# A transformer block on eight cores: own slots for attention operations, another order of the first transfers, more filler products, and operands 32 bytes on

**Trace summary.** One profiled execution on the slowest core, in us unless ns is written; L12 is line 12 of the kernel. 1 busy time (PEld: TensorE's weight loads), 2 busy tenths in 40 slices (PEclk: granted clock), 3 DMA queues, 4 the chain that ended last, 5 costly groups with the idle time before them and its releaser, 6 DMA issues.

```text
span 267.6 us, 4586 instructions; the slowest of 8 cores (264.6 to 267.6 us)
## 1 busy us (share of the span) xinstructions
PE 247.6 (93%) x1613; PEld 200.6 (75%) x1614; DVE 196.4 (73%) x349; ACT 167.1 (62%) x252; POOL 171.4 (64%) x162
## 2 busy tenths in 40 slices
PE   6239899799999999978999999999999999999995
PEld 2229898566655555553999999999999999999993
DVE  0276747857897679767899999999988898863432
ACT  1453594855565367844788777897778877564320
POOL 4334873410332104295299999999999999999440
PEclk9658999959999999999999999999999999999999
DMA  6981860300000000440441335442144410000002
GB/s 145 297 297 40 232 204 1 102 18 0 2 0 2 0 1 2 158 157 0 157 159 56 133 127 159 158 159 86 73 158 158 152 46 1 4 0 0 2 0 78
DMA packets 8502, 23.59 MB, mean 88 GB/s; under 512 B 2208, under 2 KB 2336, under 8 KB 8224
## 3 DMA queue, kind: packets, MB, share of 16 engines
q1 hardware_dynamic: 8336, 22.78, 25.6%
q10 hardware_dynamic: 144, 0.52, 0.9%
HBM read 22.77 MB, written 0.52 MB: 87 GB/s over the span
## 4 chain that ended last, share of the span: by engine, by line
PE 80%; DVE 6%; issue 4%; DMA 4%; POOL 2%; ACT 1%; POOLq 1%; SPq 0%; DVEq 0%
PE psum L958 41%; PE psum L1149 15%; PE psum L1058 7%; PE psum L1033 5%; PE psum L1013 5%; DMA x_keys<-in_x_keys 4%; PE psum L1002 2%; PE psum L975 1%; POOL dn_lo L530 1%; PE psum L1038 1%; PE psum L1086 1%; DVE stats L727 1%; PE psum L1076 1%; PE psum L968 1%; POOL rstd L494 1%
## 5 line engine op out<-in xcount | busy, mean ns | idle before, releaser
L530 POOL TENSOR_TENSOR gu_lo<-w,gu_hi 128x1024 fp32r<-128x1024 f32 x32 | 79.1, 2520 | 11.9 <-ACT gu_hi L648 11.9
L958 PE MATMUL psum<-q_stacks,gu_hi 128*128 128x256 f32 x512 | 71.8, 283 | 0.4 <-DVE q_stacks L898 0.4
L958 PEld LDWEIGHTS psum<-q_stacks,gu_hi 128*128 128x128 f32 x512 | 66.9, 191 | 2.3 <-DVE q_stacks L898 0.9
L648 ACT ACTIVATE gu_hi<-w 128x1024 fp32r<-128x1024 f32 x32 | 33.9, 1060 | 12.3 <-DVE w L852 11.4
L958 PE MATMUL psum<-q_stacks,gu_lo 128*128 128x256 f32 x256 | 41.1, 283 | 0.0
L530 POOL TENSOR_TENSOR dn_lo<-w,dn_hi 128x1024 fp32r<-128x1024 f32 x16 | 39.4, 2464 | 1.2 <-ACT dn_hi L648 1.2
L958 PEld LDWEIGHTS psum<-q_stacks,gu_lo 128*128 128x128 f32 x256 | 35.3, 192 | 0.0
L852 DVE TENSOR_TENSOR w<-values,psum 128x1024 f32<-128x1024 fp8e5 x28 | 34.0, 1213 | 0.5 <-ACT psum L642 0.5
L664 ACT ACTIVATE probs<-psum 128x512 f32<-128x512 f32 (+1 forms) x40 | 21.9, 551 | 16.4 <-PE psum L1033 10.1
L780 DVE CUSTOM_DVE_ANT_0 psum<-psum,mask_q 128x512 f32<-128x512 f32 x32 | 22.0, 701 | 6.9 <-PE psum L1013 6.5
L924 DVE SCALAR_TENSOR_TENSOR y_buf<-y_buf,psum 128x512 f32<-128x512 f32 x16 | 11.0, 688 | 20.4 <-ACT y_buf L710 20.4
(11 more groups left out here) (116 smaller groups left out, 454.8 us busy)
## 6 DMA issues: line engine op xcount, KB each, us to landing
codes<-in_codes SPq DMA_DIRECT2D x16, 768.0 KB, 4.6
gu_s<-in_gu_scales SPq DMA_DIRECT2D x16, 256.0 KB, 2.7
x_keys<-in_x_keys SPq DMA_DIRECT2D x8, 256.0 KB, 11.0
w_raw<-in_wq SPq DMA_DIRECT2D x1, 1024.0 KB, 13.5
wo_raw<-in_wo SPq DMA_DIRECT2D x1, 1024.0 KB, 6.2
w_raw<-in_wkv ACTq DMA_DIRECT2D x1, 512.0 KB, 6.7
x_own<-in_x_own SPq DMA_DIRECT2D x1, 512.0 KB, 10.4
out<-x_own SPq DMA_DIRECT2D x2, 256.0 KB, 2.0
```

Source lines behind the costliest of these rows:

```text
L530: pool.tensor_tensor(low_part_of(q, m), weight_slot(q, m)[:], f32(high_part(q, m)), ALU.subtract).then_inc(w_lo_part, 1)
L648: act.activation(high_part(q, m), weight_slot(q, m)[:], ACT.Copy).then_inc(w_hi_part, 1)
L958: mm = pe.matmul(dst, lhs(a, c), rhs(b, c), start=k == 0 and c == 0, stop=k == len(passes) - 1 and c == DC - 1)
```

**Starting point.**

| what | before |
|---|---|
| time, median of 3 (lowest to highest) | 270.62 us (270.48 to 275.45) |
| the profiled execution, its own time | 269.43 us |
| its span on the slowest core | 267.6 us |
| TensorE products busy | 247.6 us, 93% of the span |
| TensorE weight loads busy (they overlap the products) | 200.6 us, 75% |
| VectorE / GpSimd / ScalarE busy | 196.4 / 171.4 / 167.1 us |
| granted TensorE clock, 0 to 10, 10 to 20, 20 to 30 us | 0.93, 0.50, 0.89 |

**Task.**

```
x = x + attention(layernorm(x), wq, wk, wv, wo)     # rotary positions, causal softmax
h = layernorm(x)
Wg, Wu, Wd = LUT[codes] * scales                     # dequantised, 32 values a scale
x = x + (gelu_tanh(h @ Wg.T) * (h @ Wu.T)) @ Wd.T
```

**Modification.** It does five things. Every operation of stages B and C gets slots of its own in `AT` (the fixed lags go, and the slots of stage A change too); the row maximum and its reduction are separated from the piece's product. The transfer of the key and value weights moves from ScalarE's queue into SyncE's, behind key tiles 0 and 1; the rotary tables move behind key tiles 2 and 3 and are laid out on the host so that each partition reads one run of 2,560 bytes in place of ten of 256. The filler products at the start go from 10 to 17, and 5, 6 and 2 more stand behind the transposes of tiles 0, 1 and 2. A tile of 32 bytes a partition (`gap_a`, `gap_b`) in front of the buffers of stage A and of those of stages B to D moves all of them on. The second pool of free PSUM banks is opened at slot 26 in place of 17.

```diff
-START_B, AFTER_A = 13, 17
-LAG_PV, LAG_OUT_SB, LAG_OUT_PS, LAG_SCALED = 2, 2, 4, 5
-C_EARLY = (38, 40)
+GAP = 8
+AFTER_A = 26
...
-    "xt": (0, 0, 0, 0, 1, 2, 3, 7),
-    "projection": (0, 0, 0, 0, 0, 2, 5, 7, 11, 12),
+    "xt": (0, 0, 0, 0, 1, 2, 6, 9),
+    "projection": (0, 0, 0, 0, 0, 2, 6, 9, 11, 15),
...
+    "key": (19, 20, 21, 21, 34, 35, 37, 37, 41, 41, 43, 44, 45, 45, 46, 47, 47, 51, 52, 53, 53, 54, 54, 57, 57,
+        58, 58, 59, 59, 60, 60, 61, 62, 64, 64, 65, 66, 66, 67, 68),
+    "exp": (31, 31, 32, 36, 42, 42, 42, 43, 45, 45, 47, 47, 47, 47, 47, 48, 50, 52, 52, 53, 53, 53, 53, 53, 55,
+        55, 55, 55, 55, 55, 55, 57, 59, 59, 59, 60, 62, 62, 62, 62),
+    "pv": (21, 22, 32, 36, 38, 38, 41, 41, 41, 43, 45, 45, 47, 47, 47, 47, 52, 53, 53, 53, 53, 57, 57, 57, 58,
+        60, 60, 60, 60, 60, 60, 64, 64, 65, 66, 66, 68, 68, 68, 68),
+    "c_at": (62, 68, 69, 70),
+    "c_proj": (69, 70, 70, 70),
+    "c_xn": (69, 69),
+    "c_xt": (70, 70),
+    "c_xt_lo": (70, 70),
...
-    "unpack": (14, 16, 24, 24, 26, 38, 42, 44, 44, 48, 63, 63),
-    "w_full": (37, 46, 46, 50, 52),
+    "unpack": (29, 31, 31, 40, 55, 58, 58, 58, 63, 63, 63, 68),
+    "w_full": (43, 50, 66, 66, 66),
...
             with ExitStack() as scope_a:
                 sb = in_scope(scope_a)
+                sb("gap_a", GAP)
...
             with ExitStack() as scope_b:
                 sb = in_scope(scope_b)
+                sb("gap_b", GAP)
...
-        WARM_START, WARM_NORM, WARM_SPLIT = 10, 14, 6
+        WARM_START, WARM_TILES, WARM_NORM, WARM_SPLIT = 17, (5, 6, 2), 14, 6
...
             for n in range(2):
                 load_keys(n)
-            sp.dma_start(rope[:].rearrange("p (n c) -> p n c", n=ITEMS),
-                         rope_in.rearrange("(n p) c -> p n c", p=P)).then_inc(rope_dma, 16)
+            sp.dma_start(w_piece(w_raw, False), wkv_in).then_inc(w_dma[False], 16)
             for n in range(2, HALF):
                 load_keys(n)
+            sp.dma_start(rope[:], rope_in).then_inc(rope_dma, 16)
             sp.dma_start(w_piece(w_raw, True), wq_in).then_inc(w_dma[True], 16)
...
         def _(act):
-            act.dma_start(w_piece(w_raw, False), wkv_in).then_inc(w_dma[False], 16)
...
                     tr.then_inc(a_xt_ps, 1)
+                    if n < len(WARM_TILES):
+                        keep_warm(WARM_TILES[n], warm[:, 0:P], warm)
...
-                j = s - START_B
-                if 0 <= j < CHUNKS:
+                for j in at("key", s):
                     scores_by_key(j)
...
-                if 0 <= j - LAG_PV < CHUNKS:
-                    values_product(j - LAG_PV)
+                for j in at("pv", s):
+                    values_product(j)
```

More of the change, by code:

```diff
@@ L55 @@
 W_RING, W_EARLY, W_AHEAD, VALUES = 3, 2, 2, 3
-START_B, AFTER_A = 13, 17
-LAG_PV, LAG_OUT_SB, LAG_OUT_PS, LAG_SCALED = 2, 2, 4, 5
-C_EARLY = (38, 40)
+GAP = 8
+AFTER_A = 26
 EARLY = ((0, 0), (0, 1), (1, 0), (1, 1), (0, 2))
 AT = {
-    "stats": (0, 0, 0, 0, 2, 5, 5, 5),
-    "deviation": (0, 0, 0, 0, 0, 4, 6, 8),
-    "xn": (0, 1, 1, 2, 4, 5, 5, 8),
-    "xt": (0, 0, 0, 0, 1, 2, 3, 7),
-    "xt_hi": (1, 2, 2, 3, 5, 6, 7, 10),
-    "xt_lo": (0, 0, 1, 2, 6, 6, 8, 9),
-    "projection": (0, 0, 0, 0, 0, 2, 5, 7, 11, 12),
[L68 to L80, removed]
-    "w_kv_lo": (0, 0, 0, 0),
[L82 to L92, removed]
-    "unpack": (14, 16, 24, 24, 26, 38, 42, 44, 44, 48, 63, 63),
-    "w_full": (37, 46, 46, 50, 52),
-    "w_high": (39, 49, 50, 56, 58),
-    "w_low": (48, 51, 56, 56, 63),
@@ new lines @@
+    "stats": (0, 0, 0, 0, 10, 17, 19, 19),
+    "deviation": (2, 4, 8, 8, 21, 31, 33, 44),
+    "xn": (0, 0, 6, 6, 13, 17, 22, 26),
+    "xt": (0, 0, 0, 0, 1, 2, 6, 9),
+    "xt_hi": (2, 4, 9, 9, 17, 20, 26, 27),
+    "xt_lo": (0, 0, 1, 3, 25, 30, 34, 37),
+    "projection": (0, 0, 0, 0, 0, 2, 6, 9, 11, 15),
+    "v": (10, 11, 13, 16, 22, 27, 28, 29),
+    "rope": (6, 8, 14, 23, 24, 31, 36, 38, 42, 44),
+    "rotated": (17, 17, 32, 32, 33, 44, 49, 49, 53, 53),
+    "k_hi": (11, 13, 19, 20, 27, 29, 29, 35),
@@ new lines @@
+    "k_lo": (20, 30, 36, 38, 46, 51, 51, 58),
+    "k_transposed": (2, 2, 3, 5, 10, 17, 27, 32),
+    "k_stacked": (18, 21, 25, 26, 30, 32, 36, 39),
+    "q_hi": (20, 28, 32, 34),
+    "q_lo": (39, 48, 53, 53),
+    "q_transposed": (5, 13, 25, 29),
+    "q_stacked_even": (26, 31, 35, 37),
+    "q_stacked_odd": (33, 44, 46, 50),
+    "w_kv_hi": (0, 0, 1, 4),
+    "w_q_hi": (9, 9, 10, 10),
+    "w_kv_lo": (0, 0, 0, 0),
+    "w_q_lo": (4, 5, 6, 10),
+    "piece": (6, 6, 9, 9, 10, 11, 11, 14, 19, 20, 21, 22, 23, 25, 27, 31, 34, 35, 35, 36, 38, 39, 39, 39, 41, 41,
+        43, 44, 44, 44, 46, 46, 46, 47, 51, 52, 52, 52, 53, 53, 55, 58, 58, 59, 59, 59, 59, 60),
@@ new lines @@
+    "row_max": (36, 36, 37, 38, 40, 41, 42, 43, 44, 44, 44, 44, 44, 46, 47, 50, 52, 52, 52, 52, 52, 52, 52, 52,
+        52, 54, 55, 55, 55, 55, 55, 55, 56, 56, 56, 57, 57, 57, 57, 57, 61, 63, 63, 63, 63, 63, 63, 63),
+    "max_parts": (52, 52, 53, 58, 59, 60, 63, 65),
+    "max_transposed": (15, 18, 33, 37, 43, 50, 57, 61),
+    "max_stacked": (31, 31, 39, 43, 47, 51, 55, 59),
+    "out_sb": (40, 43, 46, 47, 53, 56, 62, 63),
+    "out_ps": (41, 41, 56, 56, 57, 62, 68, 69),
+    "scaled": (55, 55, 59, 63, 63, 68, 68, 68),
@@ new lines @@
+    "neg_max": (53, 55, 57, 63),
+    "key": (19, 20, 21, 21, 34, 35, 37, 37, 41, 41, 43, 44, 45, 45, 46, 47, 47, 51, 52, 53, 53, 54, 54, 57, 57,
+        58, 58, 59, 59, 60, 60, 61, 62, 64, 64, 65, 66, 66, 67, 68),
+    "exp": (31, 31, 32, 36, 42, 42, 42, 43, 45, 45, 47, 47, 47, 47, 47, 48, 50, 52, 52, 53, 53, 53, 53, 53, 55,
[3 rows of a table added]
+    "c_at": (62, 68, 69, 70),
+    "c_at_hi": (60, 64, 64, 67),
+    "c_at_lo": (67, 68, 68, 69),
+    "c_proj": (69, 70, 70, 70),
+    "c_x": (69, 69),
+    "c_deviation": (66, 68),
@@ L97 @@
+    "c_xn": (69, 69),
+    "c_kept": (68, 69),
+    "c_xt": (70, 70),
+    "c_xt_hi": (68, 68),
+    "c_xt_lo": (70, 70),
+    "wo_hi": (27, 29, 29, 37),
+    "wo_lo": (63, 64, 64, 64),
+    "pack": (16, 29, 52, 63),
+    "unpack": (29, 31, 31, 40, 55, 58, 58, 58, 63, 63, 63, 68),
+    "w_full": (43, 50, 66, 66, 66),
+    "w_high": (44, 56, 62, 65, 67),
+    "w_low": (59, 65, 65, 65, 68),
 }
@@ L327, in block_kernel @@
         pieces = [(u, h, c) for u in range(UNITS) for h in range(REP) for c in range(unit(u)[0] + 1)]
[L328 to L336, removed]
+        C_PARTS = ((0, 0, KV_HEADS), (1, 0, 2), (1, 2, 3), (1, 3, 4))
         def c_groups(n):
-            t, first, stop, _ = C_PARTS[n]
+            t, first, stop = C_PARTS[n]
             return t, range(first, stop), first * P, (stop - first) * P
-        SLOTS = range(1 + max(START_B + c_base[-1] + C_LAST, max(max(slots) for slots in AT.values())))
+        SLOTS = range(1 + max(max(slots) for slots in AT.values()))
         def last_piece(u):
@@ L350, in maxima_of @@
             return neg_part[u % 4][:].rearrange("p (h c) -> p h c", h=REP)
-        def c_tile(j, lag):
-            return c_base.index(j - lag) if j - lag in c_base else None
         items = []
         for s in SLOTS:
-            j = s - START_B
             items += [(s, "piece", n, (b_part_max, n + 1)) for n in at("piece", s)]
             items += [(s, "maxima", u, (b_mt_sb, u + 1)) for u in at("max_transposed", s)]
[L363 to L367, removed]
+            items += [(s, "out", u, (b_scaled, u + 1)) for u in at("out_ps", s)]
+            items += [(s, "c_at", n, (c_at_lo, n + 1)) for n in at("c_at", s)]
+            items += [(s, "c_proj", C_PARTS[n][0], (c_kept, C_PARTS[n][0] + 1)) for n in at("c_proj", s)
                       if C_PARTS[n][1] == 0]
-            if (t := c_tile(j, C_XT)) is not None:
-                items.append((s, "c_xt", t, (c_xt_lo, t + 1)))
+            items += [(s, "c_xt", t, (c_xt_lo, t + 1)) for t in at("c_xt", s)]
         free_banks = [(1, (a_xt_lo, HALF)), (7, (a_kt_sb, HALF))]
@@ L557, in phase_b @@
                     maximum_parts(u)
-                if (t := c_tile(j, C_X)) is not None:
+                for t in at("c_deviation", s):
                     inverse_deviation(t, c_mean, c_veps, c_rstd)
@@ L659, in phase_b @@
                                    ACT.Copy).then_inc(b_mt_sb, 1)
-                if 0 <= j < CHUNKS:
+                for j in at("exp", s):
                     n = chunk_cols(j)
@@ L664, in phase_b @@
                     act.activation(probs[j % 4][:, 0:n], bank(3 + j % 2, n), ACT.Exp).then_inc(b_exp, 1)
-                if j - LAG_OUT_SB in LAST:
-                    u = LAST.index(j - LAG_OUT_SB)
+                for u in at("out_sb", s):
                     act.wait_ge(b_pv, LAST[u] + 1)
@@ L669, in phase_b @@
                     act.activation(out_t[u % 2][:], bank(acc_bank(u), 2 * P), ACT.Copy).then_inc(b_out_sb, 1)
-                for n in c_parts(j, C_AT):
+                for n in at("c_at_hi", s):
                     t, groups, first, cols = c_groups(n)
```

(36 more changed lines are left out.)

**Predicted.** From about 20 us on TensorE was taken to bound the kernel, ahead of that waits for data. The terms 3.5 + 1 + 1.5 + 1 = 7.0 us took 270.6 to 263.6 us, between 257.5 and 269.0 us.

**Effect.** Change in run time: -8.4%.

The changed kernel takes 0.916 of the time before, with a 95% interval of 0.910 to 0.923: 8.4% less. Its profiled execution takes 247.95 us (269.43 before), and its spans are 243.5 to 246.1 us. The median over all its executions, 264.05 us, lies higher because in four of six the cores of one die ran at a lower granted clock; the ratio leaves those out on both sides.

A forecast was written before the change was run, and what follows sets the result against it.

The forecast's parts named there:

- The start: Before the projections: key tiles 2 and 3 land some 4 us earlier, 3.5 us; fillers use idle time, 1 us more.
- The attention and the norm: Slots for each operation close half the idle time in the attention, 1.5 us; the last norm's chain gives 1 us.
- The norm: Last norm: its chain has 2.35 us of issue and 1.40 us of unpacking, of which 1 us was counted as won.
- The MLP: Fused MLP, 143.21 us of busy TensorE: stays, with the same products, since the offset moves addresses alone.
- The way to the other side: In the MLP, shifted operands slow products by 5%, 7.2 us, while only the first 3.5 us are won: 274.3 us.

**Why the prediction was right in direction and wrong in size.**

The main cause of the gain is the new order of the attention's operations: it is worth 13.0 of 21.3 us, and the prediction had it at 2.5 us with the norm behind it. Put together, the medians of the spans fall in three steps: from 266.3 us (the mean of the two dies) to 259.6 us with the new transfers and fillers alone, to 246.6 us with the new slots added, and to 245.0 us with the 32 bytes as well. The steps are 6.8, 13.0 and 1.6 us, where the prediction had 7.0 us in all.

**The start, forecast 3.5 us for the transfers and 1 us for the fillers, measured 6.8 us.** The mechanism was right: with the tables' transfer out of the way the key tiles are on the chain of waits for 6.8 in place of 11.2 us, and with the new transfers and fillers alone the first projection product comes at 13.9 to 16.1 us in place of 18.7 to 21.3. In the changed kernel the clock between 10 and 20 us is at its upper level on seven cores (0.83 on the eighth); before, it was at 0.50 on seven. Only the size was low. With the old fillers alone put back in the changed kernel 1.6 us were lost; by difference the transfers brought some 5.2 us.

**The attention and the norm, forecast 1.5 + 1 us, measured 13.0 us by the medians: the step that failed.** The prediction said that TensorE bounds the kernel from 20 us on, and priced the new slots at 1.5 us, half of a loss read from a single stretch, where the profiled core showed a granted clock of 0.66. In that execution the dip was on that core alone: from the last projection product to the last values product (the product of the exponentials with the values) seven cores of before took 65.5 us and that one 68.1 us, so it cost 2.6 us on one core. The rest of the attention was taken as bound by TensorE because the profile showed it busy: from 60 to 110 us 9.8 us of every 10 or more, with no idle time in front of the values products. In that busy time it was not at its peak. On cores without a dip the way from the first projection product to the MLP went from 103.5 us (new transfers and fillers, old slots) to 91.9 us (new slots too), although its 628 products are the same. All of that lies in the attention: from the last projection product to the last values product 65.5 us became 51.0 us, while the ways ahead of it and behind it grew by 1.7 and 1.2 us. Two things closed up:

- *Fewer changes between products of 64 and of 128 columns.* The values products have a stationary operand 64 columns wide, most others one of 128. The kernel before goes into the values products and out of them 39 times, the changed one 18 times. With the new slots kept and 22 tiny products set between neighbouring values products, which made 40 rows of them again, the way from the first projection product to the MLP took 8.0 us more; the same 22 products set between 128-column products cost 2.2 us. So a way out and back costs 0.26 us without the product's own cost and 0.36 us with it, and the 21 that the change saves come to an estimated 5.5 to 7.6 us. The trace shows how: at each such change the weight load starts with its product, at most 3 ns ahead, while between 128-column products it starts 111 ns ahead in the median. The Trainium skill, TensorEngine Tiling (Array Packing), section Key Properties, says "Changing tiling mode (not just tile) drains the TensorE"; this trace agrees with it.
- *Fewer waits for other engines.* From 46 us to the MLP TensorE waited 4.4 us before, most often for VectorE's row maxima (1.5 us), and none after. Ahead of that the waits grew, so that over the whole way from the first projection product they fell from 5.2 us (new transfers and fillers, old slots) to 1.7 us, by 3.5 us. Waits are thus part of the cause, but not all of it: the kernel with the 22 products between its values products had no waits in the attention either and lost 8.0 us. That their end brought time is read from the traces; no run took away waits alone.

Together they give an estimate of 9.0 to 11.1 us for the 11.6 us of that way; the cause of the rest is open. The slots of the projections and the later opening of the second pool of PSUM banks came with the new order and were not run apart. The two need each other: with the values products of the kernel before merely taken two at a time, 20 rows in place of 39, the way from the last projection product to the last values product won only 2.4 us on six cores, because waits took as much again (2.4 us more on that way), and on two cores the clock was at half from about 55 to 75 us. The time became 1.012 of before.

**The norm.** The 2.35 us of issue and 1.40 us of unpacking, which the prediction had read on the chain ahead of the MLP, went, as counted. But the first tile's output projection moved there (2.8 us), so that stretch is 1.2 us longer; what moved is counted in the attention's gain.

**The MLP, forecast unchanged, measured 1.9 us shorter.** The prediction said that no row prices an offset and let it count nothing. Without the two tiles of 32 bytes, and nothing else changed, the MLP takes 137.4 us in place of 135.6 us.

**The way to the other side**, an offset that makes the MLP 5% slower, did not come: the offset made it 1.4% faster.

**What to carry to other kernels.**

Where an engine is busy without a gap, count what it gets through: products in a stretch, or the time from one start to the next against the columns. Here it was 136 products against 149 in the same 20 us, at a busy share of 99% or more in both. Put products of one width side by side, and check that nothing else then makes the engine wait: a wait costs its own time, and here, behind idle time, the clock fell on two of eight cores, whose attention took 8.3 us more. And a loss seen on the profiled core is worth a look at the other cores before it goes into a sum.

**What the runs showed of the hardware that was not expected.**

Between products whose stationary operands are 64 and 128 columns wide, a change out and back costs about 0.26 us (22 added products cost 8.0 us where they cut rows of 64-column products and 2.2 us where they did not). That is more than the spacing of two MLP products of 256 columns (2 x 118.4 ns). Stationary operands 2 columns wide, those of the maxima, do not show it beside 128-column ones: their loads start 36 ns or more ahead. Where the weights and operands of the MLP lie moves its products by 1.3% (gate and up, 119.9 to 118.4 ns) and 1.8% (down, 235.5 to 231.3 ns): 32 bytes on helped by as much, 160 bytes on did not (120.1 and 235.8 ns), and the reason is open.
